# Four expert products and the second normalisation move from POOL to DVE in a two-layer recurrent and expert kernel

**Profiler page.** The page is one execution under the profiler, slowest core; times in us unless marked ns, Lnnn a source line. Parts: engine busy times, 40 slices in busy tenths (PEclk is TensorE's granted clock), DMA queues, the critical chain, the costliest instruction groups (busy, mean ns, idle before and its releaser), DMA issues.

```text
span 451.4 us, 6526 instructions
## 1 busy us (share of the span) xinstructions
PE 396.5 (88%) x1862; PEld 279.3 (62%) x1863; DVE 306.8 (68%) x785; ACT 206.8 (46%) x375; POOL 255.5 (57%) x248
## 2 busy tenths in 40 slices
PE   1888676699999799877699999999999999999995
PEld 0334333588888688765476755665657566667672
DVE  5986995255564165533958969869689699676563
ACT  1569334244444356648418246255273372462221
POOL 3317896641170634036495895894966848756352
PEclk9989868899999999999999999999999999999999
DMA  8991140122003101026023032060060140502300
GB/s 253 251 417 61 49 112 24 49 58 78 0 0 112 47 1 25 0 97 221 7 94 118 1 129 105 2 229 7 3 231 2 36 174 2 182 29 68 144 25 23
DMA packets 27340, 39.12 MB, mean 87 GB/s; under 512 B 2480, under 2 KB 23600, under 8 KB 24880
## 3 DMA queue, kind: packets, MB, share of 16 engines
q1 hardware_dynamic: 25264, 34.55, 23.0%
q0 software_dynamic: 2048, 4.23, 3.1%
HBM read 29.39 MB, written 9.38 MB: 86 GB/s over the span
## 4 chain that ended last, share of the span: by engine, by line
PE 56%; DVE 18%; issue 11%; POOL 6%; ACT 6%; DMA 1%; another core or an unknown queue 1%; POOLq 0%; SPq 0%; DVEq 0%; ACTq 0%
PE ps L820 7%; PE ps L926 7%; PE ps L917 4%; PE ps L916 4%; PE ps L915 4%; PE ps L796 4%; PE ps L798 4%; PE ps L797 3%; DVE gu L1371 3%; POOL xn L392 3%; DVE ahead L1286 3%; PE ps L706 2%; PE ps L812 2%; PE ps L873 2%; PE ps L843 2%
## 5 line engine op out<-in xcount | busy, mean ns | idle before, releaser
L410 POOL TENSOR_TENSOR gu<-gu 128x512 f32<-128x512 f32 x64 | 83.3, 1306 | 61.6 <-DVE gu L1371 60.4
L608 ACT ACTIVATE gu<-gu 128x512 f32<-128x512 f32 x64 | 40.4, 631 | 114.9 <-DVE gu L1371 114.2
L915 PE MATMUL ps<-xc_round,w_round 128*128 128x512 f32 x144 | 88.2, 612 | 3.4 <-DVE gu L1359 3.0
L926 PE MATMUL ps<-gu,w2s 128*128 128x512 f32 x144 | 75.1, 605 | 2.5 <-POOL gu L410 2.5
L1371 DVE TENSOR_TENSOR gu<-ps,w_raw 128x512 f32<-128x512 f32 x64 | 43.9, 688 | 22.1 <-PE ps L917 21.7
L917 PE MATMUL ps<-xc_round,w_rest 128*128 128x512 f32 x144 | 57.2, 397 | 0.0
L916 PE MATMUL ps<-xc_rest,w_round 128*128 128x512 f32 x144 | 56.9, 395 | 0.0
L820 PE MATMUL ps<-w0d,h0T 128*128 x304 | 42.3, 284 | 9.7 <-issue 6.7
L820 PEld LDWEIGHTS ps<-w0d,h0T 128*128 128x128 f32 x304 | 41.0, 198 | 14.2 <-issue 11.4
L335 POOL DMA_INDIRECT sorted_rows<-sorted_sb,slot x32 | 35.2, 1101 | 18.1 <-ACT sorted_sb L487 9.2
L915 PEld LDWEIGHTS ps<-xc_round,w_round 128*128 128x128 f32 x144 | 27.4, 190 | 25.3 <-issue 15.1
(11 more groups left out here) (171 smaller groups left out, 818.5 us busy)
## 6 DMA issues: line engine op xcount, KB each, us to landing
w_raw<-score_rows SPq DMA_DIRECT2D x8, 1024.0 KB
sorted_sb<-score_rows SPq DMA_DIRECT2D x4, 1024.0 KB
w0d<-score_rows SPq DMA_DIRECT2D x4, 1024.0 KB
sorted_rows<-zero_rows SPq DMA_DIRECT2D x1, 2470.0 KB, 14.3
sorted_sb<-sorted_rows SPq DMA_DIRECT2D x2, 1235.0 KB, 6.5
sorted_y<-sorted_sb SPq DMA_DIRECT2D x2, 1216.0 KB, 6.2
xa<-in_x SPq DMA_DIRECT2D x8, 256.0 KB, 5.0
w_raw<-in_gate_up SPq DMA_DIRECT2D x1, 2048.0 KB, 11.8
```

The source lines that it names most:

```text
L410: pool.tensor_tensor(gu[:, e % RING, 1, :], gu[:, e % RING, 0, :], gu[:, e % RING, 1, :], ALU.mult).then_inc(s["m_h"], 1)
L608: nc.scalar.activation(gu[:, e % RING, 0, :], gu[:, e % RING, 0, :], ACT.Silu).then_inc(s["m_sg"], 1)
L915: pe.matmul(bank, w13_round[:, c], xc_round[par][:, :], start=True, stop=False)
L926: pe.matmul(ps[:, 3, :], w2s[:, w * P:(w + 1) * P], gu[:, e % RING, 1, :], start=(e == 0), stop=(e == E1)).then_inc(s["m_y"], 1)
```

**Old kernel.**

| what | value |
|---|---|
| median of 3 runs | 458.69 us (457.34 to 460.67) |
| the profiled execution, its span | 453.28 us, 451.4 us |
| TensorE matmul (PE) busy | 396.5 us, 88% |
| DVE busy | 306.8 us, 68% |
| POOL busy | 255.5 us, 57% |
| ACT busy | 206.8 us, 46% |
| second layer's loop, first `silu` of the shared expert to the last sequence's | 207.6 to 419.8 us, 7 sequences |
| 298 to 328 us: PE, DVE, ACT, POOL busy | 28.03, 24.84, 13.79, 22.79 us of 30 |
| 388 to 418 us: PE, DVE, ACT, POOL busy | 30.00, 22.38, 13.71, 17.62 us of 30 |

**Task.**

```python
xn = _layernorm(x, axis=-1)                       # x: (8, 512, 128)
# linear attention
q, k, v = elu(xn @ Wq.T + bq) + 1, elu(xn @ Wk.T + bk) + 1, xn @ Wv.T + bv
s = causal_linear_attention(q, k, v) @ Wo.T + bo
# eight experts, the best two of each token, and one shared expert
scores = softmax(xn @ gate_w.T)
out = (silu(xn @ w1s) * (xn @ w3s)) @ w2s
for e in range(8):
    xe = where(e is one of the token's two best, xn * scores[e], 0)
    out = out + (silu(xe @ w1[e]) * (xe @ w3[e])) @ w2[e]
x = x + s * silu(out)
```

**Modification.** Of the eight products of a sequence, those of experts 2, 4, 6 and 8 are made by DVE (`product`), those of experts 1, 3, 5 and 7 stay on POOL; the two kinds have their own semaphores (`m_hv`, `m_h`). The product of expert 8 stands at the head of DVE's next sequence. POOL keeps the power that gives 1/sigma (`rstd_of`), DVE does the subtraction and scaling of the rows (`normalised`). In DVE's list the shared expert's product stands ahead of the masking of the attention scores, the ranking goes from slot 0 to slot 2, the scoring from 3 to 4, and the steps of the residual and its statistics one slot later each. On TensorE and ACT the turn of the scores goes from slot 5 and bank 2 to slot 7 and bank 6, and the turn of the normalised rows, the values, query and key go one slot later.

```diff
@@ -383,15 +383,10 @@
                 pool.tensor_tensor(w13_rest[:, c], w13_raw[:, c], w13_round[:, c].bitcast(F32),
                                    ALU.subtract).then_inc(s["w13_split"], 1)
 
-            def normalised(k):
+            def rstd_of(k):
                 pool.wait_ge(s["c_var"], k + 1)
+                wait(pool, "c_xn", k)
                 pool.tensor_tensor(rstd1[:, :], var1[:, :], minus_half[:, 0:TPS], ALU.pow).then_inc(s["c_rstd"], 1)
-                pool.wait_ge(s["c_rstd"], k + 1)
-                wait(pool, "c_turned", k)
-                for t in range(TPS):
-                    last = pool.tensor_scalar(xn1[:, t, :], xa[:, TPS * k + t, :], mv1[:, t, 0:1], rstd1[:, t:t + 1],
-                                              ALU.subtract, ALU.mult)
-                last.then_inc(s["c_xn"], 1)
 
             def rest_of(k):
                 pool.wait_ge(s["c_round"], k + 1)
@@ -422,10 +417,10 @@
                 split_w13(p)
             gather(0)
             gather(1)
-            normalised(0)
+            rstd_of(0)
             rest_of(0)
             gather(2)
-            normalised(1)
+            rstd_of(1)
             query_or_key(0, 0)
             query_or_key(0, 1)
             gather(3)
@@ -433,25 +428,20 @@
                 hidden1(j, 1)
                 if j + 1 < SEQS:
                     query_or_key(j + 1, 0)
-                hidden1(j, 2)
-                if j + 1 < SEQS:
                     query_or_key(j + 1, 1)
+                hidden1(j, 3)
+                if j + 2 < SEQS:
+                    rstd_of(j + 2)
                 if j + 1 < SEQS:
                     rest_of(j + 1)
-                hidden1(j, 3)
-                if j + 2 < SEQS:
-                    normalised(j + 2)
-                hidden1(j, 4)
                 if j > 0:
                     result1(j - 1)
                 hidden1(j, 5)
                 if j < HSEQ:
                     gather(HSEQ + j, slice(0, 2))
-                hidden1(j, 6)
+                hidden1(j, 7)
                 if j < HSEQ:
                     gather(HSEQ + j, slice(2, 4))
-                hidden1(j, 7)
-                hidden1(j, 8)
 
         @block.scalar
         def _(act):
@@ -601,7 +591,7 @@
             def unit_silu(j, e):
                 if e == 0:
                     act.wait_ge(s["m_gu"], SLOTS * j + 1)
-                    wait(act, "m_h", E1 * (j - 1) + 6)
+                    wait(act, "m_hv", E1 // 2 * (j - 1) + 3)
                     nc.scalar.activation(gu[:, 0, 0, :], ps[:, BANKS[0], :], ACT.Silu).then_inc(s["m_sg"], 1)
                 else:
                     act.wait_ge(s["m_free"], SLOTS * j + 2 * e + 1)
@@ -671,16 +661,16 @@
                         feature_exp(k)
                     if u == (1 if j == 0 else 5) and k < SEQS:
                         round_of(k)
-                    if u == 6 and 0 < j < SEQS - 1:
-                        scoreT_out(k, 2)
+                    if u == 8 and 0 < j < SEQS - 1:
+                        scoreT_out(k, 6)
                     if k + 1 < SEQS:
                         if u == 3:
                             gy_silu(k + 1)
-                        if u == 13:
+                        if u == 14:
                             xn1T_out(k + 1, 6)
-                        if u == 15:
+                        if u == 16:
                             relu(k + 1, 0, 6)
-                        if u == 16:
+                        if u == 17:
                             relu(k + 1, 1, 5)
             act.wait_ge(s["m_y"], UNITS * SEQS)
             act.wait_ge(s["m_gfT"], SEQS - 1)
@@ -893,8 +883,6 @@
                 pe.wait_ge(s["c_at"], TPS * (j + 1))
                 if j + 1 < SEQS:
                     pe.wait_ge(s["c_relu"], 2 * (j + 2))
-                    if j > 0:
-                        pe.wait_ge(s["c_scoreT_out"], j + 2)
                 for c in range(TPS):
                     o = (c % 2) * (P + 1)
                     for sr in range(c + 1):
@@ -921,7 +909,7 @@
                     wait(pe, "m_gf", j)
                     pe.wait_ge(s["m_free"], SLOTS * j + 2)
                 else:
-                    pe.wait_ge(s["m_h"], E1 * j + e)
+                    pe.wait_ge(s["m_h" if e % 2 else "m_hv"], E1 // 2 * j + (e + 1) // 2)
                 w = (e + E1) % UNITS
                 pe.matmul(ps[:, 3, :], w2s[:, w * P:(w + 1) * P], gu[:, e % RING, 1, :],
                           start=(e == 0), stop=(e == E1)).then_inc(s["m_y"], 1)
@@ -1009,8 +997,9 @@
                             if sr == 3:
                                 pe.wait_ge(s["c_at"], TPS * j + 1)
                             scores(j, sr)
-                    if u == 5 and 0 < j < SEQS - 1:
-                        turn_scores(k, 2)
+                    if u == 7 and 0 < j < SEQS - 1:
+                        pe.wait_ge(s["c_at"], TPS * (j + 1))
+                        turn_scores(k, 6)
                     if u == 7 and j > 0:
                         pe.wait_ge(s["m_gf"], j)
                         pe.wait_ge(s["c_at"], TPS * j + 3)
@@ -1020,19 +1009,17 @@
                     if u == 11 and j == 0:
                         turn_scores(1, 4)
                     if k + 1 < SEQS:
-                        if u == 12:
+                        if u == 13:
+                            pe.wait_ge(s["c_scoreT_out"], j + 2)
                             turn_xn1(k + 1, 6)
-                        if u == 13:
-                            if j == 0:
-                                pe.wait_ge(s["c_scoreT_out"], 2)
-                            else:
-                                pe.wait_ge(s["m_of"], j)
+                        if u == 14:
+                            wait(pe, "m_of", j)
                             values(k + 1, 0, 4)
                             pe.wait_ge(s["c_s1"], j + 1)
                             values(k + 1, 1, 2)
-                        if u == 14:
+                        if u == 15:
                             query(k + 1, 6)
-                        if u == 15:
+                        if u == 16:
                             key(k + 1, 5)
             unit_down(SEQS - 1, E1 - 1)
             unit_down(SEQS - 1, E1)
@@ -1259,11 +1246,18 @@
                 link(last)
 
             def variances(k):
-                wait(dve, "c_xn", k)
                 for t in range(TPS):
                     last = nc.vector.bn_aggr(mv1[:, t, :], st1[:, t, :])
                 link(last)
                 nc.vector.tensor_scalar(var1[:, :], mv1[:, :, 1], LN_EPS, None, ALU.add).then_inc(s["c_var"], 1)
+
+            def normalised(k):
+                dve.wait_ge(s["c_rstd"], k + 1)
+                wait(dve, "c_turned", k)
+                for t in range(TPS):
+                    last = nc.vector.tensor_scalar(xn1[:, t, :], xa[:, TPS * k + t, :], mv1[:, t, 0:1], rstd1[:, t:t + 1],
+                                                   ALU.subtract, ALU.mult)
+                last.then_inc(s["c_xn"], 1)
 
             def values_out(k, pair, bank):
                 dve.wait_ge(s["c_v"], 2 * k + pair + 1)
@@ -1318,6 +1312,8 @@
                         stats1(k)
                     if n == T_GY[k] + 2 + 3 * k:
                         variances(k)
+                    if n == T_GY[k] + 3 + 3 * k:
+                        normalised(k)
                 if n == T_TURN + 1:
                     values_out(0, 0, 5)
                 if n == T_TURN + 2:
@@ -1363,13 +1359,21 @@
                 dve.wait_ge(s["m_gu"], SLOTS * j + u + 1)
                 if part:
                     wait(dve, "m_y", UNITS * j + e - RING + 1)
-                elif e != RING:
-                    wait(dve, "m_h", E1 * j + e - RING if e > RING else E1 * (j - 1) + e + 6)
+                elif e > RING and e % 2 == 0:
+                    dve.wait_ge(s["m_h"], E1 // 2 * j + (e - 2) // 2)
+                elif e == 1:
+                    wait(dve, "m_h", E1 // 2 * j)
                 if u in (2, E1 + 2):
                     dve.wait_ge(spread_in[u // (E1 + 2)], 16 * (j + 1))
                 c = (e - 1) % (E1 // 2) * SEQ
                 nc.vector.tensor_tensor(gu[:, e % RING, part, :], ps[:, BANKS[u % RING], :],
                                         spread[j % 2][(e - 1) // (E1 // 2)][:, c:c + SEQ], ALU.mult).then_inc(s["m_free"], 1)
+
+            def product(j, e):
+                dve.wait_ge(s["m_sg"], UNITS * j + e + 1)
+                dve.wait_ge(s["m_free"], SLOTS * j + 2 * e + 2)
+                nc.vector.tensor_tensor(gu[:, e % RING, 1, :], gu[:, e % RING, 0, :], gu[:, e % RING, 1, :],
+                                        ALU.mult).then_inc(s["m_hv"], 1)
 
             def final(j, i=None):
                 c = slice(0, SEQ) if i is None else slice(2 * P * i, 2 * P * (i + 1))
@@ -1381,13 +1385,17 @@
             for j in range(SEQS):
                 k = j + 1
                 for u in range(SLOTS):
+                    if u == 0 and j > 0:
+                        product(j - 1, E1)
```

(32 more changed lines are left out.)

**Outcome.** Run time went up by 2.2%.

The changed kernel takes 467.78 us (465.21 to 469.14, 10 runs) against 459.15 us (453.33 to 461.93, 10 runs) for the kernel before: a ratio of 1.0224, 95% interval 1.0174 to 1.0273. It is slower by 2.2%; 453.5 us, with a range up to 461, was forecast.

What follows compares the result with a forecast made beforehand. TensorE was taken as the limit of the layer-1 loop, with about 2 us idle a sequence. About 0.9 us back in each of six sequences, -5.2 us, gave 453.5 us, range 447 to 461.

Steps and rivals of the forecast that it cites:

- DVE has room: DVE, busy 25.7 us a sequence, ends near 27 us, still under TensorE's 28.9, but close.
- 0.9 us comes back in each of six sequences: Layer-1 loop: of about 2 us TensorE idles a sequence, about 0.9 us is won in each of six, -5.2 us.
- Rows are no longer behind POOL's queue: Turn of the normalised rows on TensorE: rows come one slot later, clear of POOL's queue; its 1.0 us wait should go.
- The shared expert's product no longer waits behind the ranking: First expert matmul on TensorE: the shared product runs ahead of the ranking step, so its 1.0 us wait should mostly go.
- the 2 us that were to be won in a sequence: TensorE's two waits, for shared product and normalised rows: about 2 us of a 30.9 us sequence, some 12 us over six.
- Sizes on DVE: Work moved to DVE: 0.95 us for each of four products, 1.1 us for four row scalings together, +4.9 us a sequence.
- The relief of the older steps: Five DVE steps losing about 5.5 us to POOL should lose about 2, with POOL busy some 15 instead of 23: -3.5 us.
- the 27 that I had allowed: DVE's busy time in a sequence after the change: near 27 us, against 25.7 before.
- The slot shifts: Later slots on TensorE: the rows come to the turn one slot later; the prediction gave the shifts no cost.
- The way to the other side: Products wait for POOL, DVE limits first twelve slots, TensorE's three-bank ring stalls 0.7 us more: about 463 us; slower by over 1%: 0.16.

**Why the prediction was wrong.**

The prediction: POOL's lighter load ends TensorE's 1.0 us wait for the normalised rows and its 1.0 us wait for the shared product; DVE has room; 0.9 us comes back in each of six sequences; 453.5 us. Measured: 467.78 us against 459.15.

**The main cause.** DVE got the row scaling and, just ahead of it, a product, in a part of its list where it has no slack. From slot 9 (a slot is one gate or up triple of TensorE), where it pauses for TensorE, to the end of the scaling it has 6.05 us of work, TensorE 4.4 us until it wants to turn (transpose) the scaled rows; so TensorE idles 1.8 us in each middle sequence (9.1 us in five). About 1.0 of the 6.05 us is DVE held by what POOL still does: the product took 0.99 us instead of 0.68, the first scaling 1.05 us instead of 0.34. By an estimate from these numbers a wait of about 0.8 us would be left without them; no run takes these collisions away alone. Two smaller waits come from the new slots: 0.7 us at the turn of the scores, which now asks for all four masked tiles (it was gone with DVE's ranking and scoring back in their old slots), and 0.4 us at the values. Together 2.9 us idle a sequence instead of 1.6, and a middle sequence of 31.8 instead of 30.4 us: 6.5 us in five. With the row scaling alone put back on POOL the kernel took 457.3 us and the wait was 0; with the products alone put back it took 459.6 us and the wait was 0.8. Both are level with the kernel before, so it's the two together, and neither by itself. Since the kernel with both put back on POOL, in the new slots, took 465.41 us (the kernel before beside it 458.74), the new slots also have a price of their own, which either move alone makes good.

**A second loss, partly shown.** In two of the five middle sequences of the changed kernel TensorE's granted clock falls from 1.00 to 0.50 (1.2 GHz) for about 3 us, 1.3 to 1.5 us after the 1.8 us wait has ended. It makes 31.8 us into 33.2, 2.9 us in all, and with the 6.5 us of waits gives 9.4 of the 9.5 us by which these five are longer. With the row scaling moved one slot forward, ahead of slot 10's product, the idle time of TensorE was about the same (14.9 us in five sequences against 14.4) but its longest wait 1.2 us, the clock stayed up in the five, and the kernel took 463.8 us. With the ranking and the scoring back in their old places the 1.8 us wait stayed, the whole idle time fell to 2.2 us a sequence, the clock stayed up too, and the kernel took 463.7 us. So neither the length of one wait nor the sum decides it alone, and these are single profiles; the rule that decides it is open. That the falls cost time is read from the length of the sequences; no run isolates them. By the Trainium skill, "TensorE: Matmul & The Clock Gate", section "What's actually happening", the array runs at 1.2 GHz when it has idled and at 2.4 GHz when it has been busy; the stretches of the trace lie at these two levels, 0.50 and 1.00 of full speed.

Step by step:

- *Rows are no longer behind POOL's queue, so the 1.0 us wait at the turn goes.* This is the step that failed. It counted POOL's relief and the slot won, and didn't ask where the rows would then stand in DVE's list: behind slot 11's attention step and behind slot 10's product. The wait went from 1.0 to 1.8 us. The 1/sigma was ready at 329.55 us, DVE came to the rows at 332.91. The prediction did say that most of the added work falls where DVE runs without a pause, and took the wait off all the same.
- *The shared expert's product no longer waits behind the ranking, so its 1.0 us goes.* Right: 3.0 us in five sequences became 0. But the 2 us that were to be won in a sequence were read from two sequences that had both waits; over the five it was 1.6 us, as the shared product's wait came in three of them only. And six times 0.9 us are 5.4 us, not the 5.2 of the sum.
- *Sizes on DVE.* A product was put at 0.95 us and took 0.80; four row scalings at 1.1 us and took 1.8 in one block, three of them 0.34 us each and the first 1.05, held by POOL. The relief of the older steps came: ranking from up to 3.4 us to 0.42 every time, the variance step from 0.88 to 0.17. The scoring was not relieved: its last step, 0.22 us before, took 1.23, since its new slot falls together with POOL's query and key sums, while the step ahead of it went from 1.13 to 0.55. In sum DVE went from 25.2 to 26.6 us of work in a middle sequence, under the 27 that I had allowed. The load was right and the conclusion from it wrong: an average of 84% (26.6 of 31.8) says nothing of the 6 us between slot 9 and the turn, which are full.
- *The slot shifts* were taken as free. The turn of the scores for its masked tiles and the values for ACT's copy cost 1.1 us a sequence.
- *The way to the other side* that was named, DVE as the limit of the first twelve slots with 0.7 us more a sequence and 463 us, had the right engine, and products slowed by POOL are a part of it (0.3 us, at slot 10). It sought the stall in the bank ring, which held TensorE nowhere. TensorE's added stall was 1.3 us a sequence, not 0.7, and the fall of the clock was no part of it.

On the collisions of DVE with POOL the Trainium skill, "SBUF — State Buffer", section "Who interferes with whom", says that a DVE instruction with two SBUF inputs contends with a POOL instruction that reads SBUF; it calls the shared ports an exclusive lock and puts down who blocks to the order of issue. The traces agree: in the kernel before, the ranking step took 3.4 us where POOL was at work when it began and went on with two products, 0.41 us where it began 0.23 us ahead of a product (at 364.00 us), and in the changed kernel 0.42 us with POOL idle; DVE's products out of PSUM took 0.67 to 0.69 us throughout.

**What to carry to other kernels.**

Before work is moved to an engine with room on average, find the last point where that engine waits for the consumer of the result, and add up both lists from there: its own up to the moved result, the consumer's up to its use. If its own is longer, the difference is a wait each time round, and nothing gained ahead of that point shortens it. When two moves share such a stretch, try each alone: here both single moves were level with the kernel before, and the pair was 2.2% slower.

**What was not expected of the hardware.**

TensorE's clock fell inside a loop in which TensorE was busy 91% of the time (147.3 of 161.7 us) and idled 1.8 us at most at once; each fall cost 1.4 us. And a DVE step of 32 elements a partition, normally 0.22 us, takes 1.23 us when it falls on a POOL sum: a small step in the wrong place costs as much as a large one. A row scaling of 0.34 us took 1.05 when it began while POOL made a product, and this one stood where TensorE waited for it.
